# A graph layer's product as unsplit fp32 in column tiles of 32 tokens

### Which function is being tuned?

```python
x = x + attention(layernorm(x), edges)          # seven 1024x1024 linears
x = x + mixture(layernorm(x), 8 experts)        # 8 x (two 1024x2736, one 2736x1024)
# second layer, graph part ("L1 gnn"):
h = layernorm(x) @ W.T + b                      # W is 1024x1024
msg = norm[:, None] * h[col]                    # edges and self loops
x = x + segment_sum(msg, row)
# second layer, int8 part:
x = x + int8_matmul(layernorm(x), rhs)          # rhs is 1024x1024
```

### What does the change do?

The weights and z are no longer split; z is copied once out of PSUM as fp32. Each product is of 32 tokens (a column tile of the array, so a block of 32 PSUM partitions) by 256 columns (a region: half a bank), twelve for each of 8 blocks of the contraction. Regions 0 to 2 have one block of tokens each (block r of region r) that is accumulated on partitions 96 to 127, the spare tile, so that each of the four tiles has three of the twelve. The order takes the tiles in turn. At the end three copies (two on VectorE, one on ScalarE) move the spare blocks to their places. Only then are the two halves of x updated. Three more bias rows open the spare blocks.

```diff
--- before.py
+++ after.py
@@ -220,7 +220,6 @@
         ex_at[0] = 0
         for r in range(RAW):
             w_lo.append(expert_buffer(f"w_lo{r}", [UNIT], F32R))
-        gcn_lo = nc.alloc_sbuf_tensor_at("gcn_lo", [P, KD, D], F32R, offset=ring_at + SLOTS * SLOT * 4)
         ex_at[0] = (WT2_SLOT + 1) * SLOT * 4
         x_hi = expert_buffer("x_hi", [KD, N], F32R)
         x_lo = expert_buffer("x_lo", [KD, N], F32R)
@@ -236,6 +235,7 @@
         qb = ring[0:N, 4, D:D + D // 2].bitcast(BF16)
         qT = chunked(ring[:, 4, 2 * D:2 * D + KD * N // 2].bitcast(BF16), N)
         res = ring[0:N, 5, 0:D]
+        zT = chunked(ring[:, 2, 0:KD * N], N)
 
         bank = [ctx.enter_context(nc.psum_tensor(f"bank{i}", [P, HALF], F32)) for i in range(8)]
         tbank, obank, sbank = bank[0:4], bank[4:6], bank[6:8]
@@ -312,6 +312,8 @@
         s_rinv = sem("s_rinv")
         s_rq = sem("s_rq")
         s_z = sem("s_z")
+        s_home = sem("s_home")
+        s_home0 = sem("s_home0")
         s_q = sem("s_q")
         s_res = sem("s_res")
         s_out = sem("s_out")
@@ -422,13 +424,29 @@
             return cut(ring[:, slot, at:at + n * w]), cut(w_hi[j % UNITS][:, 0:n * w]), cut(w_lo[r][:, 0:n * w])
 
 
-        GCN_UNIT = first_unit(LAST_STEP + 1) + 4
-        assert GCN_UNIT % UNITS == 0 and UNITS * UNIT == KD * D
-
-        def gcn_views(u):
-
-            cut = lambda v: v.rearrange("p (k w) -> p k w", w=D)
-            return wt[:, 2 * u:2 * u + 2, :], cut(w_hi[u][:, :]), gcn_lo[:, 2 * u:2 * u + 2, :]
+        ALL_UNITS = first_unit(LAST_STEP + 1) + 4
+
+
+        REGION, REGIONS = D // 4, 4
+        SPARE = 3
+
+        def region(r):
+
+            return obank[r // 2], slice(r % 2 * REGION, (r % 2 + 1) * REGION)
+
+        def tile_place(r, b):
+
+            return SPARE if r == b else b
+
+        def column_tiles():
+
+            queues = [[(r, b) for r in range(REGIONS) for b in range(3) if tile_place(r, b) == place] for place in range(4)]
+            return [q[i] for i in range(3) for q in queues]
+
+        def closes(r, b):
+
+            same = [i for i in (r - r % 2, r - r % 2 + 1) if tile_place(r, b) in [tile_place(i, c) for c in range(3)]]
+            return r == same[-1]
 
         def wait_x_stage(eng, n):
             wait_taken(eng, (n, 0))
@@ -792,19 +810,13 @@
                 split(NE - 1, NG, j)
 
 
-            def split_gcn(u):
-                act.wait_ge(s_unit, GCN_UNIT + u - UNITS + 1)
-                raw, hi, _ = gcn_views(u)
-                nc.scalar.copy(hi, raw).then_inc(s_hi, 1)
-
-            for u in range(3):
-                split_gcn(u)
             deviation(2)
-            split_gcn(3)
-            for hf in range(2):
-                act.wait_ge(s_s, S_Z + hf + 1)
-                nc.scalar.copy(h_hi[:, hf * HC:(hf + 1) * HC, :], sbank[(S_Z + hf) % 2][:, 0:HC * N]
-                               .rearrange("p (k n) -> p k n", n=N)).then_inc(s_z, 1)
+            act.wait_ge(s_s, S_Z + 2)
+            nc.scalar.copy(zT[:, HC:KD, :], sbank[(S_Z + 1) % 2][:, 0:HC * N].rearrange("p (k n) -> p k n", n=N)).then_inc(s_z, 1)
+
+            act.wait_ge(s_o, O_GCN + 2)
+            b, cut = region(2)
+            nc.scalar.copy(b[2 * B:3 * B, cut], b[B * SPARE:B * (SPARE + 1), cut]).then_inc(s_home, 1)
             deviation(3)
             name = ("q", 1)
             take(name, qT[:, HC:KD, :], tbank[TINDEX[name] % TB][:, :].bitcast(BF16)[:, 0:HC * N]
@@ -1166,32 +1178,27 @@
             for j in range(10, 12):
                 split(NE - 1, NG, j)
 
-            def split_gcn(u):
-                dve.wait_ge(s_hi, GCN_UNIT + u + 1)
-                raw, hi, lo = gcn_views(u)
-                nc.vector.tensor_tensor(lo, raw, hi.bitcast(F32), ALU.subtract).then_inc(s_lo, 1)
-
             dve.wait_ge(s_s, S_ROW + 1)
             nc.vector.tensor_copy(row_sum, row_sum_bank[0:1, 0:N]).then_inc(s_sd, 1)
-            split_gcn(0)
             for hf in range(2):
                 xs = x[:, hf * HALF:(hf + 1) * HALF]
-                dve.wait_ge(s_unit, GCN_UNIT)
+                dve.wait_ge(s_unit, ALL_UNITS)
                 nc.vector.tensor_tensor(xs, xs, acc_bank[hf][0:N, :], ALU.add).then_inc(s_acc, 1)
                 dve.wait_ge(s_acc, hf + 1)
                 half_stats(hf)
             norm(2, ln_t, quadrant_order=True)
-            split_gcn(1)
-            for hf in range(2):
-                half = slice(hf * HC, (hf + 1) * HC)
-                dve.wait_ge(s_z, hf + 1)
-                nc.vector.tensor_tensor(h_lo[:, half, :], chunks(sbank[(S_Z + hf) % 2][:, 0:HC * N]),
-                                        h_hi[:, half, :].bitcast(F32), ALU.subtract).then_inc(s_sd, 1)
-            split_gcn(2)
-            split_gcn(3)
+            dve.wait_ge(s_s, S_Z + 1)
+            nc.vector.tensor_copy(zT[:, 0:HC, :], chunks(sbank[S_Z % 2][:, 0:HC * N])).then_inc(s_sd, 1)
+            dve.wait_ge(s_o, O_GCN + 2)
+            for r in range(2):
+                b, cut = region(r)
+                nc.vector.tensor_copy(b[B * r:B * (r + 1), cut], b[B * SPARE:B * (SPARE + 1), cut]).then_inc(s_home0, 1)
             for hf in range(2):
                 xs = x[:, hf * HALF:(hf + 1) * HALF]
-                dve.wait_ge(s_o, O_GCN + hf + 1)
+                if hf == 0:
+                    dve.wait_ge(s_home0, 2)
+                else:
+                    dve.wait_ge(s_home, 1)
                 nc.vector.scalar_tensor_tensor(xs, obank[hf][0:N, :], dinv[:, :], xs, ALU.mult,
                                                ALU.add).then_inc(s_od, 1)
                 dve.wait_ge(s_od, O_GCN + hf + 1)
@@ -1399,14 +1406,6 @@
             for hf in range(2):
                 linear_rows(product(2 * LO + hf), hf, weights(LO), outT)
 
-            def multiply(b, x_parts, w_parts, start, stop):
-
-
-                for i, (xp, wp) in enumerate(((0, 0), (1, 0), (0, 1))):
-                    last = nc.tensor.matmul(b, x_parts[xp], w_parts[wp], start=(start and i == 0),
-                                            stop=(stop and i == 2))
-                return last
-
             def add_biases(e, s):
 
                 t, w = NG * e + s, group_width(s % NG) // 2
@@ -1527,6 +1526,10 @@
                 pe.wait_ge(s_acc, hf + 1)
                 nc.tensor.matmul(obank[hf][0:N, :], row_sum, h_row[0:1, hf * HALF:(hf + 1) * HALF],
                                  start=True, stop=False)
+            for r in range(3):
+                b, cut = region(r)
+                nc.tensor.matmul(b[B * SPARE:B * (SPARE + 1), cut], row_sum[:, B * r:B * (r + 1)],
+                                 h_row[0:1, r * REGION:(r + 1) * REGION], start=(r != 1), stop=False)
             pe.wait_ge(s_ln, 3)
             for hf in range(2):
                 b = side(S_Z + hf)
@@ -1535,18 +1538,17 @@
                     last = nc.tensor.matmul(b[:, c * N:(c + 1) * N], ln_t[:, k * P:(k + 1) * P], adjT[:, :],
                                             start=True, stop=True)
                 last.then_inc(s_s, 1)
-            for hf in range(2):
-                for u in range(UNITS):
-                    if hf == 0 and u % 2 == 0:
-                        pe.wait_ge(s_sd, S_Z + u // 2 + 1)
-                    pe.wait_ge(s_lo, GCN_UNIT + u + 1)
-                    _, hi, lo = gcn_views(u)
-                    cut = slice(hf * HALF, (hf + 1) * HALF)
-                    for i in range(2):
-                        k = 2 * u + i
-                        last = multiply(obank[hf][0:N, :], (h_hi[:, k, :], h_lo[:, k, :]),
-                                        (hi[:, i, cut], lo[:, i, cut]), False, k == KD - 1)
-                last.then_inc(s_o, 1)
+            wait_transposed(pe, half_index(LG, 1))
+            pe.wait_ge(s_sd, S_Z + 1)
+            for k in range(KD):
+                if k == HC:
+                    pe.wait_ge(s_z, 1)
+                for r, blk in column_tiles():
+                    b, cut = region(r)
+                    at_ = B * tile_place(r, blk)
+                    last = nc.tensor.matmul(b[at_:at_ + B, cut], zT[:, k, B * blk:B * (blk + 1)],
+                                            wt[:, k, r * REGION:(r + 1) * REGION], start=False, stop=(k == KD - 1 and closes(r, blk)))
+            last.then_inc(s_o, 2)
 
             pe.wait_ge(s_q, 1)
             for hf in range(2):
```

### What does the profiler show before the change?

One profiled execution on the slowest core, in us unless ns is written; L12 is line 12 of the kernel. 1 busy time (PEld: TensorE's weight loads), 2 busy tenths in 40 slices (PEclk: granted clock), 3 DMA queues, 4 the chain that ended last, 5 costly groups with the idle time before them and its releaser, 6 DMA issues.

```text
span 968.2 us, 13055 instructions
## 1 busy us (share of the span) xinstructions
PE 922.4 (95%) x4746; PEld 691.1 (71%) x4746; DVE 808.0 (83%) x615; ACT 594.6 (61%) x496; POOL 131.0 (14%) x198
## 2 busy tenths in 40 slices
PE   4799897999999999999999999999999999999995
PEld 4799863767766876787668666866686678667752
DVE  4774786678988897989898989898999889888964
ACT  0111055756867686768677766776687668676840
POOL 3650002012100210120011001100110010001100
PEclk9879998999999999999999999999999999999977
DMA  9999987788999899999999999999999989999500
GB/s 258 338 221 211 240 266 296 272 285 281 397 376 386 295 408 372 373 309 411 363 360 338 391 370 348 359 387 375 325 374 384 379 308 400 377 383 308 222 1 16
DMA packets 120090, 308.93 MB, mean 319 GB/s; under 512 B 10364, under 2 KB 47408, under 8 KB 120064
## 3 DMA queue, kind: packets, MB, share of 16 engines
q1 hardware_dynamic: 100832, 293.23, 84.9%
q10 hardware_dynamic: 15360, 14.68, 6.5%
q0 software_dynamic: 3872, 0.67, 0.5%
HBM read 307.80 MB, written 0.39 MB: 318 GB/s over the span
## 4 chain that ended last, share of the span: by engine, by line
PE 86%; DVE 6%; DMA 3%; ACT 2%; issue 1%; ACTq 1%; SPq 0%; DVEq 0%
PE bank L1431 47%; PE bank L1446 24%; PE bank L1270 5%; PE bank L1277 3%; DVE w_lo L1046 3%; DMA ring<-in_L_gnn_wiv_dram 1%; PE bank L1455 1%; DMA ring<-in_L_gnn_wk_dram 1%; PE bank L1416 1%; PE bank L1406 1%; PE bank L1563 1%; DMA ring<-in_L_gnn_wq_dram 1%; ACTq L649 1%; PE bank L1310 1%; DVE ring L971 0%
## 5 line engine op out<-in xcount | busy, mean ns | idle before, releaser
L1046 DVE TENSOR_TENSOR w_lo<-ring,w_hi 128x2048 fp32r<-128x2048 f32 (+3 forms) x288 | 593.9, 2094 | 85.8 <-ACT w_hi L712 85.4
L712 ACT CAST w_hi<-ring 128x2048 fp32r<-128x2048 f32 (+3 forms) x288 | 495.6, 1739 | 205.6 <-PE bank L1431 132.1
L1431 PE MATMUL bank<-w_hi,x_hi 128*96 128x512 f32 (+1 forms) x768 | 194.1, 375 | 0.0
L1431 PE MATMUL bank<-w_hi,x_lo 128*96 128x512 f32 (+1 forms) x768 | 190.9, 370 | 0.0
L1431 PE MATMUL bank<-w_lo,x_hi 128*96 128x512 f32 (+1 forms) x768 | 190.4, 370 | 0.0
L1431 PEld LDWEIGHTS bank<-w_hi,x_lo 128*96 128x96 f32 x768 | 123.7, 162 | 36.6
L1431 PEld LDWEIGHTS bank<-w_lo,x_hi 128*96 128x96 f32 x768 | 123.1, 162 | 36.5
L1431 PEld LDWEIGHTS bank<-w_hi,x_hi 128*96 128x96 f32 x768 | 119.6, 162 | 37.3 <-issue 5.0
L1446 PE MATMUL bank<-w_hi,h_hi 128*96 128x512 f32 (+1 forms) x340 | 94.2, 395 | 0.0
L1446 PE MATMUL bank<-w_hi,h_lo 128*96 128x512 f32 (+1 forms) x340 | 93.7, 394 | 0.0
L1446 PE MATMUL bank<-w_lo,h_hi 128*96 128x512 f32 (+1 forms) x340 | 93.6, 394 | 0.0
(11 more groups left out here) (212 smaller groups left out, 603.4 us busy)
## 6 DMA issues: line engine op xcount, KB each, us to landing
ring<-in_L_ffn_W_dram SPq DMA_DIRECT2D x144, 1024.0 KB, 8.1
ring<-in_L_ffn_Wg_dram SPq DMA_DIRECT2D x64, 1024.0 KB, 6.4
ring<-in_L_ffn_Wg_dram SPq DMA_DIRECT2D x32, 688.0 KB, 5.3
ring<-in_L_ffn_W_dram SPq DMA_DIRECT2D x32, 688.0 KB, 4.1
ring<-in_L_gnn_wo_dram SPq DMA_DIRECT2D x2, 2048.0 KB, 14.2
arena<-in_L_ffn_rhs_dram SPq DMA_DIRECT2D x8, 512.0 KB, 8.6
ring<-in_L_ffn_W_dram SPq DMA_DIRECT2D x8, 512.0 KB, 8.7
ring<-in_L_gnn_wq_dram ACTq DMA_DIRECT2D x16, 128.0 KB, 7.6
```

Source lines behind the costliest of these rows:

```text
L712: nc.scalar.copy(hi, raw).then_inc(s_hi, 1)
L1046: nc.vector.tensor_tensor(lo, raw, hi.bitcast(F32), ALU.subtract).then_inc(s_lo, 1)
L1431: last = nc.tensor.matmul((gate_banks, up_banks)[kind][hb][0:N, 0:w], xp[:, k, :], part[:, i, hb * w:(hb + 1) * w], start=False, stop=(par ...
```

### How fast was the old version?

| | |
|---|---|
| median of 3 runs | 970.93 us |
| the profiled execution | 969.89 us, span 968.2 us |
| TensorE busy | 922.4 us (95%), mean granted clock 0.971 |
| VectorE, ScalarE busy | 808.0 us (83%), 594.6 us (61%) |
| granted clock 932.8 to 936.3 us of the span | 0.50 |
| granted clock 936.3 to 952.0 | 0.91 |
| VectorE's update of one half of x, its statistics | 0.75 us, 0.69 us |
| the second half's update starts | 949.44 us |

### What did the forecast say?

The prediction took the last 40 us as a serial chain: start near 936.6, 1.2 us half-clock loss and 20.5 of product, then copies and first half's update, put the second update 11.5 us later; forecast 981.5 us, range 971.5 to 984.5.

### What happened to the run time?

The edit hardly moved the run time (+0.39%).

| | before | changed | ratio, 95% interval |
|---|---|---|---|
| first measurement, medians | 970.31 us (14 runs) | 973.85 us (14 runs) | 1.0039 (1.0024 to 1.0054) |
| second measurement | 969.86 us (11 runs) | 975.20 us (6 runs) | 1.0048 (1.0030 to 1.0066) |

The kernel became slower by about 4 us. The forecast was 981.5 us with a range from 971.5 to 984.5: the direction and the range held, the forecast rise of 10.6 us was two to three times the measured one (3.5 and 5.3). The profiled execution of the changed kernel took 974.25 us, span 972.4.

The account below looks back on a forecast made before the run.

Parts of the forecast that it names:

- how many tiles overlap: Second layer's product, 192 records: 10.2 us if four tiles always overlap, 20.5 us if only two, the latter thought likelier.
- both theories: For the product's tiles: a waiting second record holds back the next tile (20.5 us), or all four tiles overlap (10.2).
- the blocking one: In the product, matmuls start in program order, a product's second record holds back the next tile: 20.5 us, 6 in 10.
- the term: Second layer's product with two tiles overlapping, 96 x 0.213 = 20.5 us, plus about 1.2 us lost to the half clock.
- Its sum: Start near 936.6, product end near 958.3, then copies and first half's update; second update near 961, not 949.4: plus 11.5 us.
- The columns: Columns streamed in the product do not become fewer; an fp32 record takes 427 ns for 512, about 213 for 256.
- The wait for the low halves: Second layer's product waits 4.41 us for the low halves of its weights; the change removes that wait.
- The bias rows: Three added region bias products may delay the start of the chain's last part by up to 1.3 us.
- The copies: Behind the product, two copies of about 0.35 us each come before the updates.
- The lost overlap: First half's update and statistics, 1.45 us, formerly done under the second half, now come after the product.
- The counter-case: All four tiles overlap, product ends near 948, copies and first half's update give that back: about 972 us, within 0.2%.

Follow-up runs that it names:

- second measurement: The changed kernel run once more, nothing altered, beside the kernel before on the same chip: 975.20 us, ratio 1.0048.
- tile after tile: Changed kernel with the same 96 products reordered: per contraction block, one column tile's three products, then the next tile's, instead of in turn; 978.96 us in one execution.

### Why was the prediction right in direction and wrong in size?

**What made the kernel slower.** Giving up the split made the product little shorter or not at all, and the form of the tiles added work to a serial chain. Against the kernel before, in the two profiles of the change: three added bias rows put 1.65 us ahead of the aggregation; two copies on VectorE put 0.94 us behind the product; the first half's update and statistics, 1.50 us, no longer run under the second half's matmuls; and the stretch from the aggregation's start to the product's end became 1.45 us shorter in one profile and 0.07 longer in the other. That is 2.65 and 4.16 us up to the second update of x. The rest of the span, with the last product, returned 1.06 and 0.27 of it. What remains, 1.6 and 3.9 us, stands against measured differences of medians of 3.5 and 5.3, ratios 1.0039 (1.0024 to 1.0054) and 1.0048 (1.0030 to 1.0066). With the added bias rows alone left out the kernel took 971.46 us, ratio 1.0006 (0.9985 to 1.0026); with rows and copies left out 969.19 us, ratio 0.9987 (0.9964 to 1.0010). These two parts, 2.6 us of the chain, are the main cause, shown by taking them away. The stretch up to the product's end became at best 1.45 us shorter, which pays for no more than the lost overlap of 1.50 us.

**The failed step: how many tiles overlap.** The prediction said that the two records of an fp32 product sit next to each other on one tile, that the second would hold back the products for other tiles, and that only two tiles would overlap: 20.5 us for the product. It took 11.40 us in one profile and 12.92 in the other, with four records starting within 0.1 us. By these starts the second record of a product waits at its tile, 0.43 us at half clock, while the next products go on to theirs. That matmuls start in program order was the author's assumption: no row of the kernel before showed it. The evidence used was the rate of 32 records of 96 columns on tiles 64 wide, 1.25 us or 40 ns each, and it could not decide this: with two tiles both theories give it. The start of the same records could. If the second record held back what follows, the first would run alone for about 80 ns (the later pairs of records there come 82 ns apart). The timeline of the kernel before, cut off at 141.60 us, shows two:

```profile
141.56 0.30 PE L1392 MATMUL bank<-ring,arena 96*64 96x96 f32 x2
```

They start at 141.556 and 141.562, and the two after them at 141.689 and 141.696. The later ones come in pairs, 6 ns within a pair and 82 from pair to pair, while one record's columns take about 80 (246 ns less 163); so the second one here is the next product's, on the other tile. It was right to compute both theories and wrong to give the blocking one six chances in ten on a rate that fits both. With the half clock the term stood at 21.7 us and measured 11.4 and 12.9: 9 to 10 us too much, more than the whole miss of 7.6. Its sum also gives 11.5 us above 970.9, or 982.4, where it forecast 981.5 without saying why.

The single starts of the run tile after tile show the same for four tiles. The three products of one tile are six records there, and the fourth record to start (939.705 us) came 6 ns after the third (939.699), so it is on another tile, while three records of the first tile, earlier in the program, had yet to start. The trace does not name a record's tile; this goes by the order of the products in the kernel and by the 0.43 us that one record keeps a tile. So a record on a free tile started before earlier ones that waited at a busy tile. How much a busy tile can hold was not measured by itself. In this order three records started per step in place of four, and the product took 18.11 us: the hold is small, and the turn-by-turn order is what kept all four tiles fed (11.40 and 12.92 us).

**The columns: right.** The prediction had 427 ns for an fp32 record of 512 columns at full clock and 213 for one of 256. By the distance of the starts they took 429 (L1277 of the kernel before, 592 with its latency) and 216 (379 with it), at half clock 853 (unsplit without tiles) and 427. The split matmuls of 512 columns started 0.23 us apart at full clock (939.33, 939.56 and 939.79 us in the kernel before). By that, 192 records on four tiles are 10.4 us at full clock, against 11 for the 48 split matmuls. The product could not become much shorter, and did not: before, it ran from 936.27 to 949.3 us, 13.1 us with 3.0 at half clock, up to 939.28. Without tiles, unsplit fp32 took 15.08 us and the kernel 971.25 us, ratio 1.0001 (0.9988 to 1.0015).

**The wait for the low halves: worth little.** The chain of the kernel before charges 4.41 us to the splitting of the weights. TensorE started 15 matmuls of the first columns meanwhile, in part at half clock. The timeline shows what was lost:

```profile
941.40 0.39 PE L1406 MATMUL bank<-w_hi,h_lo 128*96 128x512 f32 x1
941.63 0.39 PE L1406 MATMUL bank<-gcn_lo,h_hi 128*96 128x512 f32 x1
942.13 0.16 PEld L1406 LDWEIGHTS bank<-w_hi,h_hi 128*96 128x96 f32 x1 [0.56 <-DVE gcn_lo L1172]
942.13 0.47 PE L1406 MATMUL bank<-w_hi,h_hi 128*96 128x512 f32 x1
```

The weight loads stood still for 0.56 us, and the next matmul started 0.50 us after the last in place of 0.23: some 0.3 us. Removing the splitting can bring little more than that; the prediction called the 4.41 us a removed wait but rightly took them off no sum.

**What was priced well.** The bias rows "by up to 1.3" cost 1.65. The copies, 0.35 each by a copy of another shape, took 0.43 and 0.45. The lost overlap, 1.45, took 1.50. The counter-case in which all four tiles overlap is what happened; its "about 972" was 2 to 3 us low, in part since it left the added bias rows out (1.65).

**The clock.** In every trace the granted clock fell to half 1.2 to 2.0 us after the first update, in the few matmuls behind the experts (three in 929.4 to 932.8 us of the kernel before), and rose again during the product. It stayed at half for 10.2 us in five traces and 13.7 us in two; the two are of kernels with the added bias rows, but the third kernel trace with them shows 10.2. In the late case the product had 4.8 us at half clock in place of 1.7 and took 1.5 us longer. Whether the rows make the late rise likelier is open: two of three with them against none of four without them. The mean granted clock of all runs points that way. With the added rows it was 0.967 or less in 15 of 21 runs, in the kernels without them, the one before included, in 8 of 76. As an estimate from these clocks, 0.967 in place of 0.971 over 970 us is 7.8 us more at half clock. How the rows would do this is not shown.

**What stays open.** The medians' differences are 1.4 to 2.0 us above what the stretch behind the first update accounts for in the two profiles. In these profiles the changed kernel also came later to the experts' end, where both kernels have run the same work: at 930.28 and 928.28 us, the kernel before at 927.67. The 2.0 us between the two are chance: up to there the clock stood at half for 41.0 us in the one and 34.1 in the other. The variants of the experiments came between 926.4 and 928.9 us, the earliest with 30.7 us at half clock. But three profiles of the new code (the change once, its variants twice) have the same 34.1 us as the kernel before and came 0.6 to 1.3 us later than it. With runs of one kernel 6 us apart or more and one profile of the kernel before, this can't be assigned.

### What carries over to other kernels?

When a tiling gives the array's idle part new work, price what the shape needs besides: here the spare blocks needed their own opening rows and copies home, and made the output complete only at the end, which cost 4.1 us of chain against a product at most 1.5 us shorter. A wait that the chain charges to another engine is worth only the idle time of the engine behind it (here some 0.3 us of 4.41). Give consecutive products to different tiles in turn (11.40 and 12.92 us, tile after tile 18.11), and before a forecast turns on an overlap, look for a row that the two theories explain differently; a steady rate may fit both where the first records of the stretch fit only one.

### What did the runs show of the hardware?

- Four column tiles of 32 ran fp32 products with 128 rows of contraction fully side by side: 4 records per 0.43 us at half clock, 192 records in 11.40 us with 1.7 us at half clock.
- A busy tile did not block the tiles behind it at once, but the order mattered: in turn four records started per record's time (0.43 us at half clock), tile after tile three, and the product took 18.11 us in place of 11.40 and 12.92. Already in the kernel before, with two tiles, a record on the second tile started 6 ns after the one on the first, where one tile's records come 82 ns apart: the first product's second record did not hold it back.
- An fp32 record of 512 columns for 96 tokens took 429 ns at full clock from start to start (853 at half), one of 256 columns for 32 tokens 216 on its tile (427 at half).
- The added one-row bias products cost by their 256 columns, not by their one row: six records in 2.69 us at half clock, one after another on the same tile, 427 ns from start to start, as on one tile for the product's records of 128 rows.
- VectorE's copy of 32 by 256 from PSUM to PSUM on other partitions took 0.43 to 0.45 us.
- The same kernel's clock rose after 10.2 us at half clock in one execution and after 13.7 in another, which moved its product from 11.40 to 12.92 us.
